# Issuing TensorE and ScalarE work in blocks of four steps, with whole second products

## What was changed

TensorE and ScalarE go through `at` four steps at a time. Within a block the score and shifted products stand in a new order, still alternating between the two halves of the rows, and two whole second products of 512 columns stand where four halves stood. Projections, the mixed heads and the output products come at the start of a block. The transposed maxima come first in a block and use a bank of `t_ps` instead of one of `r_ps`. On the DMA queue the gathers are issued three steps earlier and stand behind the maxima rows, which are now two steps ahead of them, and the spreads come two to three steps later. The reciprocals of the denominators and what follows them come some steps sooner; the reciprocal for the last batch's first half comes two steps later; and VectorE takes over the first tile of the last batch's division.

```diff
-            for at in range(FIRST, LAST):
+            for at in range(FIRST, LAST, BLOCK):
+                if (n := maxima_at(at)) is not None:
+                    ...
+                    transposed_maxima(n)
...
-                ahead, now = score_step(at), shifted_step(at)
-                if ahead is not None:
-                    scores(ahead, 0)
-                if now is not None:
-                    shifted_scores(now, 1)
-                    shifted_scores(now, 0)
-                if ahead is not None:
-                    scores(ahead, 1)
-                chunk, half = divmod(at - PV_LAG, 2)
-                if 0 <= chunk < STAGES * TILES:
-                    weighted_values(*divmod(chunk, TILES), half)
+                late = (at - BLOCK) // PAIRS
+                shifted(at, 1)
+                score(at, 0)
+                shifted(at, 0)
+                score(at, 1)
+                score(at + 1, 0)
+                shifted(at + 1, 1)
+                weighted_values(late)
+                score(at + 1, 1)
+                shifted(at + 1, 0)
+                shifted(at + 2, 1)
+                score(at + 2, 0)
+                score(at + 2, 1)
+                shifted(at + 2, 0)
+                weighted_values(late + 1)
+                shifted(at + 3, 1)
+                score(at + 3, 0)
+                score(at + 3, 1)
+                shifted(at + 3, 0)
...
-            def weighted_values(m, c, half):
+            def weighted_values(chunk):
...
                 for j in range(GH):
-                    mm = pe.matmul(o_ps[32 * j:32 * j + 32, cols], v_slot[:, m % V_SLOTS, c, j, :],
-                                   probs[:, c, j // 2, j % 2, cols], ...)
+                    mm = pe.matmul(o_ps[32 * j:32 * j + 32, :], v_slot[:, m % V_SLOTS, c, j, :],
+                                   probs[:, c, j // 2, j % 2, :], ...)
...
 def maxima_at(at):
-    return stage_at(at, -1, 3)
+    return stage_at(at, -1, 4)
...
             def transposed_maxima(m):
-                bank = ring_bank("maxima")
+                bank = t_bank("maxima")
...
# ScalarE: maxima copy first in the block, then the other copies, then
-                if (step := shifted_step(at)) is not None:
-                    exp(step, 1)
-                    exp(step, 0)
+                for step in range(at, at + BLOCK - 1):
+                    if shifted_step(step) is not None:
+                        exp(step, 1)
+                        exp(step, 0)
...
+                if shifted_step(at + BLOCK - 1) is not None:
+                    exp(at + BLOCK - 1, 1)
+                    exp(at + BLOCK - 1, 0)
...
# DMA queue: maxima rows, gathers
-                if (m := stage_at(at, -1, 4)) is not None:
+                if (m := stage_at(at, -1, 5)) is not None:
                     sp.wait_ge(maxima_read, m + 1)
...
-                if (m := stage_at(at, 0, -22)) is not None:
+                if (m := stage_at(at, -4, 7)) is not None:
                     gather(m)
...
# GpSimd: the split of the maxima
-                if (m := stage_at(at, -1, 1)) is not None:
+                if (m := stage_at(at, -1, 2)) is not None:
                     split_maxima(m)
...
# VectorE: reciprocals of a batch's denominators
-                if (b := batch_at(at, 5, 3)) is not None and b < BATCH - 1:
+                if (b := batch_at(at, 5, 1)) is not None and b < BATCH - 1:
```

More of the change, by code:

```diff
@@ L33 @@
 LEAD = 16
-PV_LAG = 4
-FIRST, LAST = -22, STAGES * STEPS + 9 * STEPS
+BLOCK = 4
+FIRST, LAST = -28, STAGES * STEPS + 9 * STEPS
 SLOTS = 6
@@ L74, in query_at @@
 def query_at(at):
-    return prepared_at(at, -8, 4, -15)
+    return prepared_at(at, -8, 4, -16)
 def key_at(at):
-    return prepared_at(at, -7, 2, -13)
+    return prepared_at(at, -7, 0, -12)
 def value_at(at):
-    return prepared_at(at, -7, 6, -11)
+    return prepared_at(at, -7, 4, -8)
 def maxima_at(at):
-    return stage_at(at, -1, 3)
+    return stage_at(at, -1, 4)
 def mixed_at(at):
@@ L95, in first_dens_at, with uses_before, shifted_uses @@
 def first_dens_at(at):
-    return at == (STAGES - 2) * STEPS + 6
+    return at == (STAGES - 1) * STEPS
 def out_at(at, half):
-    b = batch_at(at, 7, 2 + 4 * half)
+    b = batch_at(at, 7 + half, 4 - 4 * half)
     return b if b != BATCH - 1 else None
+def uses_before(kinds):
+    before, count = [], {}
+    for kind in kinds:
+        before.append(count.get(kind, 0))
+        count[kind] = count.get(kind, 0) + 1
+    return before
 def ring_uses():
-    kinds, before, count = [], [], {}
-    for at in range(FIRST, LAST):
-        here = []
+    kinds = []
+    for at in range(FIRST, LAST, BLOCK):
         if query_at(at) is not None or key_at(at) is not None:
-            here.append("qk")
+            kinds.append("qk")
         if value_at(at) is not None:
-            here.append("value")
-        if maxima_at(at) is not None:
[L115 to L128, removed]
+            kinds.append("value")
+        if mixed_at(at) is not None:
+            kinds.append("mixed")
+        if first_dens_at(at):
+            kinds.append("dens")
+        if out_at(at, 0) is not None or out_at(at, 1) is not None:
+            kinds.append("out")
+        for step in range(at, at + BLOCK):
+            if score_step(step) is not None:
+                kinds += ["score", "score"]
+    return kinds
+def shifted_uses():
+    kinds = []
+    for at in range(FIRST, LAST, BLOCK):
+        if maxima_at(at) is not None:
+            kinds.append("maxima")
+        for step in range(at, at + BLOCK):
+            if shifted_step(step) is not None:
+                kinds += ["shifted", "shifted"]
+    return kinds
 def rope_table():
@@ L288, in body @@
         last_att_ready = sem("last_att_ready")
+        last_tile_ready = sem("last_tile_ready")
         last_z_full = sem("last_z_full")
@@ L300, in body, with ring_banks, t_banks @@
         SPREAD = 3 * 16
-        RING_KINDS, RING_BEFORE = ring_uses()
-        def ring_banks(*kinds):
-            return iter([n % RING for n, kind in enumerate(RING_KINDS) if kind in kinds])
+        RING_KINDS, T_KINDS = ring_uses(), shifted_uses()
+        RING_BEFORE, T_BEFORE = uses_before(RING_KINDS), uses_before(T_KINDS)
+        def ring_banks(kind):
+            return iter([n % RING for n, k in enumerate(RING_KINDS) if k == kind])
+        def t_banks(kind):
+            return iter([n % T_BANKS for n, k in enumerate(T_KINDS) if k == kind])
         def rope_count(b, side, steps):
@@ L360, in _ @@
             for at in range(FIRST, LAST):
-                if (b := prepared_at(at, -7, 4, -11)) is not None:
+                if (b := prepared_at(at, -7, 2, -11)) is not None:
                     sp.wait_ge(qk_read, b * 2)
@@ L377, in _ @@
                         ).then_inc(mrow_done[m % 2], 16)
-                if (m := stage_at(at, 0, -22)) is not None:
-                    gather(m)
                 if (m := stage_at(at, 1, 5)) is not None and m % 2 == 1 and m < STAGES - GROUPS:
@@ L400, in _ @@
                         .then_inc(att_in_done, 16)
-                if (b := batch_at(at, 5, 5)) is not None and b < BATCH - 1:
+                if (b := batch_at(at, 5, 2)) is not None and b < BATCH - 1:
                     sp.wait_ge(rcp_ready, b + 1)
@@ L407, in _ @@
                         .then_inc(rcp_out_done, 16)
-                if (b := batch_at(at, 5, 7)) is not None and b < BATCH - 1:
+                if (b := batch_at(at, 5, 4)) is not None and b < BATCH - 1:
                     sp.wait_ge(rcp_out_done, (b + 1) * 16)
@@ L412, in _ @@
                         .then_inc(att_in_done, 16)
-                if (b := prepared_at(at, -5, 4, 3)) is not None:
+                if (b := prepared_at(at, -5, 6, 6)) is not None:
                     sp.wait_ge(rope, rope_count(b, 1, ROPE_STEPS))
@@ L419, in _ @@
                         spread(b, side)
-                if (b := batch_at(at, 9, 0)) is not None and b < BATCH - 1:
+                if (m := stage_at(at, -4, 7)) is not None:
+                    gather(m)
+                if (b := batch_at(at, 9, 1)) is not None and b < BATCH - 1:
                     sp.wait_ge(norm, (b + 1) * NORM_STEPS)
@@ L445, in _ @@
             uses = iter(range(len(RING_KINDS)))
-            t_uses = iter(range(STAGES * STEPS * 2))
-            read = {"score": s_read, "qk": qk_read, "value": v_read, "maxima": maxima_read, "mixed": mixed_read, "dens": last_rcp_ready,
+            t_uses = iter(range(len(T_KINDS)))
+            read = {"score": s_read, "qk": qk_read, "value": v_read, "mixed": mixed_read, "dens": last_rcp_ready,
                     "out": z_read}
@@ L456, in ring_bank, with t_bank @@
                 return n % RING
+            def t_bank(kind):
+                n = next(t_uses)
+                assert T_KINDS[n] == kind
+                if n >= T_BANKS:
+                    pe.wait_ge(p_ready if T_KINDS[n - T_BANKS] == "shifted" else maxima_read, T_BEFORE[n - T_BANKS] + 1)
```

(121 more changed lines are left out.)

## The computation

```python
xq, xk, xv = heads(x @ wq.T), heads(x @ wk.T), heads(x @ wv.T)
xq, xk = rope(xq), rope(xk)
scores = einsum('bqhd,bkhd->bhqk', xq, xk) / sqrt(8)
out = einsum('bhqk,bkhd->bqhd', softmax(scores), xv)
x = layernorm(x + out @ wo.T)
x = layernorm(x + x @ sign(weight).T)
```

## Baseline

| | before |
|---|---|
| time, median of 3 | 755.3 us |
| profiled execution, its own time | 753.77 us |
| its span | 752.0 us |
| TensorE busy | 720.5 us (96%) |
| VectorE busy | 667.0 us (89%) |
| ScalarE busy | 621.7 us (83%) |
| GpSimd busy | 403.6 us (54%) |

### Its profile

The page is one execution under the profiler, slowest core; times in us unless marked ns, Lnnn a source line. Parts: engine busy times, 40 slices in busy tenths (PEclk is TensorE's granted clock), DMA queues, the critical chain, the costliest instruction groups (busy, mean ns, idle before and its releaser), DMA issues.

```text
span 752.0 us, 18487 instructions
## 1 busy us (share of the span) xinstructions
PE 720.5 (96%) x6600; PEld 228.5 (30%) x6600; DVE 667.0 (89%) x1120; ACT 621.7 (83%) x1219; POOL 403.6 (54%) x690
## 2 busy tenths in 40 slices
PE   3789999999999999999999999999999999999996
PEld 1223233233333323333333333333323333323234
DVE  4589998999999899999989999998999999899944
ACT  0138988989888898988988898898898989898993
POOL 4174528384654838465473946547393654723324
PEclk9559999999999999999999999999999999999999
DMA  6633443644544453554545455454435545433201
GB/s 215 165 102 98 147 121 101 166 113 144 147 140 127 133 158 101 160 143 129 138 138 143 100 166 141 137 132 145 130 100 184 132 129 131 140 112 79 63 18 29
DMA packets 78555, 95.85 MB, mean 127 GB/s; under 512 B 15360, under 2 KB 50176, under 8 KB 78464
## 3 DMA queue, kind: packets, MB, share of 16 engines
q1 hardware_dynamic: 78464, 94.67, 44.4%
HBM read 47.22 MB, written 38.76 MB: 114 GB/s over the span
## 4 chain that ended last, share of the span: by engine, by line
PE 68%; DVE 23%; DMA 4%; issue 2%; POOL 1%; SPq 1%; ACT 0%; POOLq 0%; DVEq 0%
PE o_ps L491 26%; DVE neg_max L733 21%; PE r_ps L476 17%; PE t_ps L467 10%; PE r_ps L502 5%; PE r_ps L544 4%; PE r_ps L520 2%; PE r_ps L507 2%; DMA att<-rcp_scr 1%; DVE sums L758 1%; DMA rcp_scr<-den_rcp 1%; PE r_ps L514 1%; DMA qk_swap<-qk_raw 1%; DMA qk_slot<-qk_scr 0%; DVE last_rcp L764 0%
## 5 line engine op out<-in xcount | busy, mean ns | idle before, releaser
L733 DVE TENSOR_REDUCE neg_max<-r_ps 128x1 f32<-128x512 f32 x1024 | 625.8, 681 | 57.4 <-PE r_ps L476 56.9
L639 ACT ACTIVATE probs<-t_ps 128x512 f32<-128x512 f32 x1024 | 549.5, 597 | 16.0 <-PE t_ps L467 7.9
L476 PE MATMUL r_ps<-qk_slot 48*128 48x512 bf16 x1024 | 321.2, 391 | 14.5 <-DMA qk_slot<-qk_scr 12.5
L491 PE MATMUL o_ps<-probs,v_slot 128*32 128x256 f32 x4096 | 326.5, 391 | 0.8 <-issue 0.8
L467 PE MATMUL t_ps<-qk_slot 51*128 51x512 bf16 x1024 | 307.0, 383 | 0.0
L476 PEld LDWEIGHTS r_ps<-qk_slot 48*128 48x128 bf16 x1024 | 72.9, 94 | 240.3 <-DVE neg_max L733 107.7
L491 PEld LDWEIGHTS o_ps<-probs,v_slot 128*32 128x32 f32 x4096 | 81.1, 108 | 182.8 <-issue 142.7
L821 POOL TENSOR_TENSOR rope_b<-qk_swap,cos_sin 128x512 f32<-128x512 f32 x30 | 38.1, 1270 | 78.6 <-DMA qk_swap<-qk_raw 78.6
L840 POOL CAST max_parts<-neg_max 128x16 bf16<-128x16 f32 x64 | 12.7, 198 | 120.3 <-DVE neg_max L733 120.3
L467 PEld LDWEIGHTS t_ps<-qk_slot 51*128 51x128 bf16 x1024 | 63.0, 94 | 10.6 <-ACT probs L639 4.2
L899 POOL TENSOR_TENSOR sq<-z 128x512 f32<-128x512 f32 x30 | 31.2, 1040 | 49.6 <-ACT z L674 49.6
(11 more groups left out here) (92 smaller groups left out, 406.1 us busy)
## 6 DMA issues: line engine op xcount, KB each, us to landing
qk_slot<-qk_scr SPq DMA_DIRECT2D x256, 128.0 KB, 3.6
qk_scr<-parts SPq DMA_DIRECT2D x32, 384.0 KB, 3.0
qk_scr<-parts SPq DMA_DIRECT2D x32, 256.0 KB, 3.2
qk_swap<-qk_raw SPq DMA_DIRECT2D x30, 256.0 KB, 3.5
o_scr<-o_sum SPq DMA_DIRECT2D x30, 256.0 KB, 2.0
x_all<-x_t SPq DMA_DIRECT2D x16, 256.0 KB, 3.1
qk_scr<-parts SPq DMA_DIRECT2D x32, 128.0 KB, 3.1
att<-o_scr SPq DMA_DIRECT2D x15, 256.0 KB
```

The lines of the kernel that those rows point to most:

```text
L476: pe.matmul(r_ps[:, ring_bank("score"), :], qk_slot[rows, m % SLOTS, 0, u, P * c:P * c + P], qk_slot[rows, m % SLOTS, 1, u, :], start=True ...
L491: mm = pe.matmul(o_ps[32 * j:32 * j + 32, cols], v_slot[:, m % V_SLOTS, c, j, :], probs[:, c, j // 2, j % 2, cols], start=(c == 0 and m % ...
L639: act.activation(probs[:, c, u, h, :], t_ps[:, n % T_BANKS, :], ACT.Exp, scale=SCALE).then_inc(p_ready, 1)
L733: dve.tensor_reduce(neg_max[:, m % 3, h, u, c:c + 1], r_ps[:, next(score_banks), :], AX.X, ALU.max, negate=True).then_inc(s_read, 1)
```

## Timing with the edit

The kernel now needs 3.4% more time.

The changed kernel takes 781.65 us against 755.85 us in the same comparison (medians of four executions each): ratio 1.0338, 95% interval 1.0309 to 1.0367. It is slower, outside the predicted range and on the other side.

A forecast was written before the change was run, and what follows sets the result against it. TensorE was taken to bound the steady part, with VectorE setting the pace after the change. From 755.3 us, 26 over some 15.5 batches and 1 at the end come off, near 729; plus 3 for late rows gives 732, between 717 and 749.

The forecast's parts named there:

- TensorE set the pace, and the blocks would free it: Steady part: TensorE, 43.0 of 43.4 us per batch, falls to about 39.6; a batch takes 41.7, 1.7 us saved.
- The further saving in the longer runs of score products: Score products in blocks of four steps: about 0.11 us estimated saved per removed switch, as for whole second products.
- The sum before its allowance for the row: Whole kernel: 755.3 us less 27 us, near 729, before 3 us are added for late maxima rows.
- Three engines close to each other, tied by few banks: Steady part: engines within 2 us, tied by four score and three shifted-score banks, miss VectorE's 40.4 us floor; 41.7 taken.
- Some stages wait for their row, 3 us in all: Shifted products: some stages wait for their maxima row, for which 3 us are added to the total.
- The way to the other side: Maxima row late by 1.5 us in each of 64 stages: TensorE and ScalarE stand, about 765 us; slower 0.11.
- reciprocals sooner: End of the kernel: earlier reciprocals shrink it by perhaps 1 us.
- The end shrinks by 1 us: End of the kernel: perhaps 1 us shorter through the earlier reciprocals.
- The start stayed: Start of the kernel: claimed to stay as it was, with no saving.

## Review

### Why the prediction was wrong

**The main cause.** The DMA queue, which SP issues in program order, also carries the maxima row that TensorE's shifted products need. The change put a wait of SP for the reciprocals' write to DRAM, and the broadcast behind that wait, ahead of a maxima row: the wait and the broadcast moved from step 7 to step 4 of a stage, and the row from step 4 to step 5. The write takes 4.2 us to land (1.7 us before), since the 512 KB exchange of raw queries and keys is issued right ahead of it; with the exchange alone moved two steps later, behind the write, it took 2.1. About once per batch the row is late, TensorE stands for 2.7 us on average (38.3 us in 14 times) and then works at a lower clock: after one of these stands a second product took 1.86 us in place of 0.99, at a granted clock of 0.55. With the broadcast moved behind the row, and GpSimd's product with it moved back so that GpSimd does not stand there instead, the kernel took 730.8 us: 51 us less than the changed kernel, 24 less than the one before. All blocks and all arithmetic were the same. With only GpSimd's product moved back it took 783.5 us, with only the broadcast moved 797.3.

**TensorE set the pace, and the blocks would free it: right.** A whole second product was to take 1.03 us in place of twice 0.57; it took 0.99 to 1.00. The further saving in the longer runs of score products, estimated at as much again, was not measured by itself. A batch was to go from 43.4 to 41.7 us. Without the late row, in the kernel of 730.8 us, it takes 41.5: VectorE's 323 instructions from 200 to 400 us, 67 per batch. The sum before its allowance for the row was 729 us, and this kernel took 730.8.

**Three engines close to each other, tied by few banks: no more costly than allowed for.** In the changed kernel TensorE's weight loads waited 184.6 us for ScalarE, the longest entry of its list, which looks like a proof that the blocks themselves cost. The same wait is 189.1 us in the kernel of 730.8 us, so it does not account for the 51 us between the two; what it costs in either was not isolated. That VectorE then sets the pace is not shown: from 200 to 400 us that kernel's TensorE was busy 193.9 us and its VectorE 192.2.

**Some stages wait for their row, 3 us in all: the step that failed.** The row cost 38.3 us of standing and a lower clock after it, and taking it out gave 51 us. The way to the other side was seen in the right place, the row, but by the wrong mechanism. The row was to be late by 1.5 us in each of 64 stages, by ScalarE's exponentials and the time of issuing. In fact it is late in 14 of 64, about one stage of four, because the queue stands for another transfer. The price named for it does not come out either: 64 stands of 1.5 us are 96 us, which on the sum of 729 us makes 825, and how this becomes the 765 us that were named is not worked out. The prediction took "reciprocals sooner" for a gain at the end and did not follow the queue's program order: step 4 of the broadcast comes ahead of step 5 of the row, and ahead of the broadcast stands a wait for a transfer.

**The lower clock after a stand: not in the sum at all.** After one stand of 2.6 us for the row VectorE had stood 2.24 us for the missing scores, and it stood 1.30 and 1.17 us more while TensorE worked at the lower level, 1.2 GHz, so the stand itself is about half of the loss there. The Trainium skill, "TensorE: Matmul & The Clock Gate", section "Loop structure matters more than you think", says that a long wait for a transfer between products lets TensorE go cold, so that the product after it runs cold. The trace agrees: the granted clock was 1.00 from 424 to 430 us, TensorE was busy 0.38 us of the next 3, and 0.55 followed from 433 to 440 us. This is one of the heavier places: in the 7 us after the thirteen longer stands the granted clock was 0.53 to 0.66 in six and 0.76 in seven. How the 51 us divide between the stands and the clock was not isolated.

**The length of the trip: a cause of delay only while something needed soon stands behind it.** With the exchange alone moved behind the write, the write landed in 2.1 us, the kernel took 750.8 us, and the wait for the row was 20.5 us. With the exchange left in front (the write landing in 4.0 us), but the row ahead of the broadcast and GpSimd's product three steps later, it took 730.8. The Trainium skill, "DMA: Bandwidth & Descriptors", section "Queues, rings and completion order", says that each DMA engine takes the descriptors of a ring in order, which fits a small write that lands late behind a large transfer: 4.2 us against 2.1.

**The end shrinks by 1 us: not seen.** From the end of the last second product to the end of the span it took 12.4 us before (739.6 to 752.0) and 12.7 us after (768.3 to 781.0). The start stayed, as forecast: the first shifted product starts at 46.5 us, against 47.6 before.

**What stays open.** With the exchange moved back as well as the broadcast and GpSimd's product, the kernel took 743.2 us, 12 more than with the exchange in front. TensorE then waits 19.4 us for GpSimd's product, against 7.7 us, and GpSimd's rotation, ahead of that product, waits 92.0 us for the exchange, against 83.5. How much of the 12 us that explains was not isolated.

### What to carry to other kernels

Before moving a step on an in-order engine, read what waits right ahead of and behind its new place: a wait for a transfer makes everything behind it late, even when nothing behind it needs that transfer. Ask the same of every engine that takes its result, since a wait removed from one queue can come back on the next: here the broadcast moved alone made 797 us out of 782, and moved together with its reader 731. A sum of engine times can be right while the time is wrong, so a forecast should name, for each moved wait, the next instruction in program order and when it is needed.

### What was not expected of the hardware

A stand of 2.6 us cost TensorE a further stretch of about 7 us at a granted clock of 0.55, in which a second product took 1.86 us in place of 0.99. Shorter stands had the same consequence in some places and not in others. In the kernel with only the exchange moved (750.8 us), two stands of 1.86 us for the row ended at 283.82 and 414.77 us. In the 7 us after the first the granted clock was 1.00, after the second 0.76 (in each line the third figure from the end is the clock, and the two behind it are the DMA engines' busy share and GB/s):

```profile
283.82:290.82 7.00, 7.00 (x49) 1.81 (x49) 6.00 (x10) 6.20 (x14) 6.61 (x12) 1.00 0.19 50
414.77:421.77 7.00, 7.00 (x37) 1.54 (x37) 5.06 (x8) 4.78 (x10) 6.62 (x12) 0.76 0.20 54
```

With the broadcast and GpSimd's product moved as well (743.2 us), a stand of 1.56 us for GpSimd's product, ended at 112.40 us, fell in a window, 110 to 120 us, with a granted clock of 0.83. In the kernel of 730.8 us, whose waits for that product are also up to 1.6 us, the clock was 1.00 in every window of 100 us from 100 to 700 us. So the length of a stand alone did not tell here whether the clock would fall.
